# A decoder layer on one core: cross scores of two heads on the upper and lower half of the array, and output weight loads at the roundings

### Which function is being tuned?

```python
x = layernorm(x + attn(x, Wqkv, Wo))               # 16 heads of 128, 2 kv heads, rotary, softcap 30, causal
x = layernorm(x + xattn(x, ctx, mask, wq, ..., bo))
x = layernorm(x + ffn(x, Wr, br, W1, W2))           # 16 blocks of 64, top 4 by router, gelu

def xattn(x, cond, mask, ...):                      # 16 heads of 16 channels
    q = w8a8_linear(x, wq, bq)                      # rows quantised to 8-bit integers
    k = cond @ wk.T + bk
    v = cond @ wv.T + bv
    scores = einsum('bhnd,bhld->bhnl', q, k) * inv_sqrt_d + mask
    o = einsum('bhnl,bhld->bhnd', softmax(scores), v)
    return w8a8_linear(o, wo, bo)
```

### What was edited?

Cross scores: the zeros and the second copy in `qS` go. One copy over all 128 partitions replaces two copies over 64 each, and each score product takes 64 rows: head m = 0 on partitions 0 to 63, m = 1 on partitions 64 to 127, in turn, into two banks. `qS` holds two quads alternately (g % 2), so its writer waits for the scores of quad g - 2 instead of g - 1. The memset of `qS` on GpSimd goes. Output weights: in the first sequence the load for pair n + 3 is issued at the store of pair n, where it was issued at the projection of pair n. `ORDER` is another string with the same operations.

```diff
-CONSTS = 13
+CONSTS = 12
@@
 ORDER = (
-    "rrrrrmsmrmssrrmrrmsmmrssmsmrmmmmmmmrmssrrrmmmmmmcsssmmmmmccmmmmrrmcccccmmmcmrcmmrsrmcccssmcmmmrmmsmssrxmm"
...
+    "rrrrrmsmrmssrrmrsrmmmmrsssmrmmmsrsmmmmmrrmmmmmmmmmrsssmmcmmrmmccmmmmrrcccmcccmmrrcsssmmmmmccrmmsrcssxmmmr"
...
@@
-            for j in range(WO_SLOTS):
+            for j in range(WO_FLAT):
                 load_wo(0, j)
@@
                 elif kind == "wo":
                     store_wo(i)
-                elif kind == "proj" and b * PAIRS + i + WO_SLOTS < B * PAIRS:
+                    if i + WO_FLAT < PAIRS:
+                        load_wo(0, i + WO_FLAT)
+                elif kind == "proj" and PAIRS <= b * PAIRS + i + WO_SLOTS < B * PAIRS:
                     load_wo(*divmod(b * PAIRS + i + WO_SLOTS, PAIRS))
@@
                 ps = [claim("xscore", b, g, t, m) for m in range(2)]
                 wait_for(pe, "k_T", b, g)
-                wait_for(pe, "q_T", b, 2 * g + 1, t)
-                if b == 0:
-                    pe.wait_ge(consts_set, CONSTS)
-                for m in range(2):
-                    for m2 in range(2):
-                        ins = mm(ps[m][:, m2 * T:(m2 + 1) * T], qS[:, t, m2, m, :], kS[:, g, m2, :],
-                                 start=True, stop=True)
-                    ins.then_inc(filled, 1)
+                wait_for(pe, "q_T", b, g, t)
+                for m2 in range(2):
+                    for m in range(2):
+                        r = slice(64 * m, 64 * m + 64)
+                        ins = mm(ps[m][:, m2 * T:(m2 + 1) * T], qS[r, t, g % 2, m2, :], kS[r, g, m2, :], start=True, stop=True)
+                        if m2:
+                            ins.then_inc(filled, 1)
@@
             def turn_q(b, g, t):
 
-                wait_filled(act, "xscore", *((b, g - 1) if g else (b - 1, QUADS - 1)), t, 1)
-                if b == 0:
-                    act.wait_ge(consts_set, CONSTS)
-                for m in range(2):
-                    r = slice(64 * m, 64 * m + 64)
-                    evacuate(qS[r, t, :, m, :], bank("turn_q", b, g, t)[r, 0:2 * P].rearrange("p (a q) -> p a q", a=2),
-                             "turn_q", b, g, t, "q_T")
+                wait_filled(act, "xscore", *((b, g - 2) if g >= 2 else (b - 1, g + QUADS - 2)), t, 1)
+                evacuate(qS[:, t, g % 2].rearrange("p a q -> p (a q)"), bank("turn_q", b, g, t)[:, 0:2 * P],
+                         "turn_q", b, g, t, "q_T")
@@
-                g.memset(qS[:].bitcast(F32), 0.0).then_inc(consts_set, 1)
```

More of the change, by code:

```diff
@@ L147 @@
 ORDER = (
-    "rrrrrmsmrmssrrmrrmsmmrssmsmrmmmmmmmrmssrrrmmmmmmcsssmmmmmccmmmmrrmcccccmmmcmrcmmrsrmcccssmcmmmrmmsmssrxmm"
[L149 to L152, removed]
+    "rrrrrmsmrmssrrmrsrmmmmrsssmrmmmsrsmmmmmrrmmmmmmmmmrsssmmcmmrmmccmmmmrrcccmcccmmrrcsssmmmmmccrmmsrcssxmmmr"
+    "mrrmmssmmsmmmymmmmcyssxysmmmmxymmmmmmmxmxrxxmxxyyrrxxyyxxxyyxmmyxmyyxxxyrrmymsssyxxxyyryyxmrmsmxyxmsysmmr"
+    "rrxyccmmmmmmxxcssssmycccyxmmsyxmmmysmmmxyrmmmyxmmmrxyrnmmyxxxyyrrymyxxxxyxxynyxmyyxxxymmyyxxxmmssyysryyxr"
+    "mmyysxmmyssxyynxccyxnnnnxyymmmsssnxccccyxmmmmyxmmmmmxrxyxxxynxynxxxyxxryxxxxyymyxxxyyyxymyyyxyyxmmysynxss"
+    "yxmcmmyymmmmmcymmymmmnnncncnccmyyxxyxnyxyxnynxxxyxxxyyxxxxyyxxyyyyxxyyyyxxxyyynxyxynxnnxynyxnynnnnnnnnnnn"
     "nnnnnn")
@@ L183 @@
 PER_TILE = {"ln1": 5, "rstd1": 1, "ln2": 6, "ln3": 5, "rstd2": 1, "rstd3": 1, "y1_bias": 1, "quant_y": 6, "quant_o": 6, "y_T": 1,
-            "query": 4, "q_T": 2 * QUADS, "xmasked": 4 * QUADS, "xexp": 4 * QUADS, "probs_T_even": QUADS,
+            "query": 4, "q_T": QUADS, "xmasked": 4 * QUADS, "xexp": 4 * QUADS, "probs_T_even": QUADS,
             "probs_T_odd": QUADS, "xout": QUADS, "xattn": 2, "o_T": 1, "z_T": 2, "z_lo": 1, "route": 10,
@@ L342, in released @@
                 "mix": ("attn", i), "turn": ("attn_T", 2 * i + 1), "ctx": ("kv", 4 * i + 1), "turn_x": ("y_T", 0),
-                "query": ("query", 0), "turn_k": ("k_T", i), "turn_q": ("q_T", 2 * i + 1),
+                "query": ("query", 0), "turn_k": ("k_T", i), "turn_q": ("q_T", i),
                 "xscore": ("xmasked", 4 * i + 2 * k + 1),
@@ L1332, in constants @@
                 g.memset(best[:, :, 0:8 - TOPK], -1.0).then_inc(consts_set, 1)
-                g.memset(qS[:].bitcast(F32), 0.0).then_inc(consts_set, 1)
                 g.memset(keep[:], 0.0).then_inc(consts_set, 1)
-                pool.wait_ge(consts_set, 10)
+                pool.wait_ge(consts_set, 9)
                 select(identb_s[:], [[-1, P]], 0, 1, ALU.is_equal)
                 select(pick_s[:], [[P, HT], [1, P]], 0, -BLK, ALU.is_ge)
-                pool.wait_ge(consts_set, 12)
+                pool.wait_ge(consts_set, 11)
                 select(pick_s[:], [[-P, HT], [-1, P]], BLK - 1, BLK, ALU.is_ge)
```

### Where does the old version spend its time?

The page is one execution under the profiler, slowest core; times in us unless marked ns, Lnnn a source line. Parts: engine busy times, 40 slices in busy tenths (PEclk is TensorE's granted clock), DMA queues, the critical chain, the costliest instruction groups (busy, mean ns, idle before and its releaser), DMA issues.

```text
span 398.4 us, 9013 instructions
## 1 busy us (share of the span) xinstructions
PE 376.6 (95%) x3038; PEld 322.9 (81%) x3038; DVE 299.9 (75%) x900; ACT 247.2 (62%) x526; POOL 148.8 (37%) x173
## 2 busy tenths in 40 slices
PE   7989998999999999998999999999999988899893
PEld 6768886878899988787998896888888877679783
DVE  2998998758778687878887888897888687777603
ACT  1666545644676984555579847598983439984230
POOL 6598545546824604245553122142113321000101
PEclk9999999999999999999999999999999999999999
DMA  7981554644335433033444110130123000000000
GB/s 266 369 294 44 171 169 149 199 150 91 119 107 134 129 112 81 26 107 128 129 143 132 30 54 28 41 105 9 62 81 100 8 2 20 8 3 2 26 2 26
DMA packets 21404, 38.42 MB, mean 96 GB/s; under 512 B 2544, under 2 KB 12144, under 8 KB 21360
## 3 DMA queue, kind: packets, MB, share of 16 engines
q1 hardware_dynamic: 20272, 36.80, 29.8%
q10 hardware_dynamic: 1088, 1.05, 0.8%
HBM read 25.52 MB, written 5.24 MB: 77 GB/s over the span
## 4 chain that ended last, share of the span: by engine, by line
PE 74%; DVE 7%; DMA 5%; ACT 4%; POOL 4%; issue 3%; SPq 1%; POOLq 0%; DVEq 0%; ACTq 0%
PE bank L479 10%; PE acc L585 9%; PE bank L671 7%; PE bank L552 5%; PE bank L732 5%; PE bank L529 5%; PE bank L752 5%; PE bank L683 4%; PE bank L660 4%; PE bank L611 4%; PE bank L566 3%; PE bank L555 3%; DMA rope_s<-rope_t 2%; PE bank L537 2%; DMA xs<-in_wo 2%
## 5 line engine op out<-in xcount | busy, mean ns | idle before, releaser
L914 ACT ACTIVATE xs<-xs,xneg 128x256 f32<-128x256 f32 x128 | 54.4, 500 | 9.1 <-DVE xneg L1191 8.8
L1359 POOL TENSOR_TENSOR a_lo<-a_flat,a_hi 128x512 fp32r<-128x512 f32 x32 | 41.6, 1302 | 26.7 <-ACT a_flat L829 26.7
L1377 POOL TENSOR_TENSOR small<-small,half 128x1 f32<-128x1 f32 x24 | 13.2, 550 | 101.6 <-DVE small L1077 101.6
L585 PE MATMUL acc<-wo_s,a_hi 128*128 128x256 f32 x256 | 49.8, 293 | 0.7 <-POOL a_lo L1359 0.6
L1191 DVE CUSTOM_DVE_ANT_0 xs<-bank,mask_s 128x256 f32<-128x256 f32 x128 | 46.3, 419 | 3.0 <-PE bank L660 2.7
L1348 POOL TENSOR_TENSOR q_T<-q_T,rope_s 128x512 f32<-128x512 f32 x24 | 30.8, 1285 | 45.6 <-DMA rope_s<-rope_t 45.4
L552 PE MATMUL bank<-v_s,p_near 128*128 128x129 f32 x256 | 41.7, 277 | 2.8 <-POOL p_far L1366 1.8
L585 PEld LDWEIGHTS acc<-wo_s,a_hi 128*128 128x128 f32 x256 | 39.3, 189 | 4.0 <-POOL a_lo L1359 2.8
L552 PEld LDWEIGHTS bank<-v_s,p_near 128*128 128x128 f32 x256 | 35.2, 191 | 6.7 <-issue 4.8
L479 PE MATMUL bank<-x_hi,wqkv_hi 128*128 128x256 f32 x124 | 37.6, 304 | 0.2 <-DVE q_T L1047 0.2
L585 PE MATMUL acc<-wo_s,a_lo 128*128 128x256 f32 x128 | 35.9, 281 | 0.0
(11 more groups left out here) (169 smaller groups left out, 999.0 us busy)
## 6 DMA issues: line engine op xcount, KB each, us to landing
wo_s<-wo_parts SPq DMA_DIRECT2D x24, 512.0 KB, 3.4
rope_s<-rope_t SPq DMA_DIRECT2D x54, 128.0 KB, 2.3
wo_parts<-wo_s SPq DMA_DIRECT2D x8, 512.0 KB, 3.7
xs<-in_wo SPq DMA_DIRECT2D x8, 256.0 KB, 5.7
stage<-in_wqkv SPq DMA_DIRECT2D x2, 512.0 KB, 6.3
xp_T<-in_wqkv SPq DMA_DIRECT2D x2, 512.0 KB, 8.0
y<-in_x SPq DMA_DIRECT2D x4, 256.0 KB, 3.0
ctx_s<-in_ctxT SPq DMA_DIRECT2D x4, 256.0 KB, 2.8
```

The lines of the kernel that those rows point to most:

```text
L585: ins = mm(acc[:, t, :], a[x], wo_s[:, slot, w, m, :], start=(j == 0 and t == 0 and m == 0 and p == 0), stop=(j == PAIRS - 1 and m == 1 an ...
L914: activation(xs[:, t, m, m2, :], xs[:, t, m, m2, :], ACT.Exp, bias=xneg[:, t, m, m2:m2 + 1], scale=-1.0)\
L1359: g.tensor_tensor(a_lo[:, j % 2], a_flat[:, j % 2], a_hi[:, j % 2].bitcast(F32), ALU.subtract)\
```

### What were the times without the change?

| | before |
|---|---|
| time, median of 3 runs | 398.35 us (396.69 to 400.66) |
| profiled execution, own time | 400.16 us |
| its span | 398.4 us |
| TensorE matmul busy (PE) | 376.6 us, 95% |
| TensorE weight load busy (PEld) | 322.9 us, 81% |
| VectorE busy (DVE) | 299.9 us, 75% |
| ScalarE busy (ACT) | 247.2 us, 62% |
| GpSimd busy (POOL) | 148.8 us, 37% |
| TensorE granted clock | full in all slices but the end |

### What was predicted before the run?

The prediction took TensorE to bound the kernel nearly everywhere. From 398.35 us it took 7 for cross scores on halves, 0.5 for ScalarE's copies and 0.5 for output weight loads: about 390.4 us, range 384 to 398.5.

### Did it help?

Run time went down by 1.2%.

| | before | after |
|---|---|---|
| time, median of 6 runs each | 397.88 us (396.57 to 400.66) | 392.92 us (392.39 to 394.29) |
| ratio, 95% interval | | 0.9879 (0.9851 to 0.9908) |
| span of the profiled execution | 398.4 us | 392.5 us |
| PE busy | 376.6 us | 374.3 us |
| ACT busy | 247.2 us | 231.3 us |

What follows compares the result with a forecast made beforehand.

Steps and rivals of the forecast that it cites:

- The main term of its sum: Cross scores: products on the two halves overlap, giving back 8.6 us over 32 groups, of which 7 us were counted.
- TensorE bounds the kernel nearly everywhere, so what is taken from it counts nearly in full, and what is taken from ScalarE counts little.: Whole kernel: TensorE matmuls busy 376.6 of 398.4 us, almost never idle from 120 to 320 us; ScalarE 62% busy.
- a loss to take off its gain: At the start and between 320 and 360 us TensorE idles some 5 us, so 8.6 us was counted as 7.
- The halves of the array give back 32 x 0.27 = 8.6 us.: Cross scores: each of 32 groups shrinks from about 0.56 us to about 0.28 us as both halves work together.
- 0.28 less two turns of 0.12: Cross score group on halves: two turns of about 0.12 us and a rest for entering and leaving, about 0.28 us.
- The estimate of 36 ns apiece: Products on quarters of the array: 512 matmuls of 277 ns make only 18.5 us busy; halves were assumed to behave alike.
- The 0.56 us for a group on the full array: Cross scores before: four products of one quad and tile hold the array about 0.56 us; 32 groups, 18 us.
- ScalarE's halved copies give 0.5 us.: Query copies: 32 in place of 64 of 363 ns, 11.6 us less, on the path only in the last sequence.
- The earlier output weight loads give 0.5 us.: One 6.48 us load on the chain at 40.71 us; earlier issue brings 1 us at most, counted as 0.5.
- a risk: New order adds waits for banks or VectorE, halves do not overlap: about 401.5 us; slower by over 1% given 0.11.

### Why the prediction held in its time and missed in its reasons

The forecast was 390.4 us with a range of 384 to 398.5; the measured time is 392.92 us against 397.88, a ratio of 0.9879 (0.9851 to 0.9908). Direction and range were right. The main term of its sum was not: it expected 7 of its 8 us from the products on halves, which are worth about 1 by count. That waits it had hardly counted made up for it, and brought the time within 2.5 us of the forecast, is luck.

**Main cause.** The kernel is faster because waits of TensorE are gone, and they went because three parts act together: a new order of operations that puts more work ahead, output weight loads that are early enough for this order, and one copy of the queries in place of two, so that ScalarE keeps up with it. The sum of TensorE's gaps over 0.4 us fell from 20.0 to 13.2 us, 4.0 us of it in the first 100 us and 3.4 us between 320 and 365 us. The first of these two is the work of the order with the early loads: with these two parts alone the gaps of the first 100 us are 3.3 us. The second needs the order and the single copy: from 320 to 365 us the gaps are 5.3 us with the old order and 5.6 with two copies, where the changed kernel has 3.1. But then TensorE pays 24.5 us around the cross scores (their products and the waits ahead of and between them), where it paid 19.5 before, and the gain is lost again; with the single copy and the products on halves it pays 16.6. Taking one part away from the changed kernel (392.9 us) costs the whole gain each time: with the old order it took 400.2 us (ratio to before 1.0069), with the late loads 403.6 us (1.0129), with two copies again 399.3 us (1.0023). Nor is a part enough alone, where it was run: the early loads alone took 397.6 us (1.0023), halves and single copy alone 399.7 us (1.0064). The order by itself was not run; with the early loads, but padded products and two copies, it took 400.4 us (1.0076). And of the cross scores' part it is the copies that count, not the halves.

**"TensorE bounds the kernel nearly everywhere, so what is taken from it counts nearly in full, and what is taken from ScalarE counts little."** The first part holds, 95% busy. The rest was the wrong guide: a busy share of 95% left some 20 us of gaps, and these gaps were where the gain was to be had. The prediction had looked at them only as a loss to take off its gain.

**"The halves of the array give back 32 x 0.27 = 8.6 us." This is the step that failed.** Its premise was right: products on the two halves start 3 ns apart and run at the same time. The Trainium skill, "TensorE: Matmul & The Clock Gate", Part 3 on packing small matmuls, says that small products on distinct row groups run concurrently, starting some 4 ns apart; the trace agrees, with 3. What was mis-sized is the change from the full array to the halves and back. It was put at 0.04 us per group (0.28 less two turns of 0.12) and measured 0.29: a lone group (the four score products of one quad of heads and one tile) costs 527 ns in place of 479, and two groups in a row 765 in place of 958. The changed kernel has 14 lone groups and 9 pairs, so the gain is 1.1 us by count. The whole kernel's time doesn't resolve even that: with each product over all 128 rows, all else as changed, it was 394.4 us, a ratio of 0.9886 (0.9855 to 0.9917) against 0.9879. The Trainium skill, "TensorEngine Tiling (Array Packing)", Tiling Modes, Key Properties, says that changing the tiling mode drains TensorE. The trace is in line with that: the first half weight load begins 201 ns after the start of the last full matmul, where the next full matmul would have started after 109 ns.

The trace of the kernel before held this cost already. The products on quarters come 16 or 32 in a row; the first starts 203 ns after the full matmul ahead of it, and the next full matmul 203 ns after the last (medians). The estimate of 36 ns apiece took only the rate inside such a run. The 0.56 us for a group on the full array was read too long as well: it counts from a first start that comes 27 ns after the transpose ahead, while the group adds 0.48 us.

**"ScalarE's halved copies give 0.5 us."** Wrong by a factor of ten. 32 instructions of about 363 ns are missing. Put back alone, they make the kernel 1.4% slower (1.0023 over 0.9879), over 5 us; TensorE waits for them in the open for 3.4 us, and pays 5.9 us more around the scores in all. ScalarE is busy only 59% of the time, but in some quads the scores follow closely behind the copy that they need: with two copies 10 of the 32 groups start 0.15 us or less behind their own copy, with one copy 5. In the old order the single copy was run only together with the halves, and the two were worth nothing (1.0064).

**"The earlier output weight loads give 0.5 us."** Near enough for the old order, where they gave nothing that can be measured (1.0023, 0.9996 to 1.0051). In the new order they are a condition: without them the kernel is 2.5% slower (1.0129 over 0.9879), since ScalarE stands for 5.9, 4.2 and 7.5 us at roundings. TensorE idles for 3.8 us at a stretch, and behind that it has the lower clock for 3.4 us.

**The order itself** had no term in the sum. It came in only as a risk, and it is the part that the other two serve: by 100 us TensorE has done 625 matmuls, 588 before; with the late loads it had done 568.

**What stays open.** Why halves and single copy alone came out 0.6% slower: around the scores TensorE paid less there than before (17.7 against 19.5 us). Whether the order gains something without the early loads in the old form of the cross scores wasn't tried. Nor is it shown which letters of the order remove the early waits. The second buffer of the queries was not tried alone either; in the fixed order each transpose of queries stands behind the scores of the quad before it anyway, so that its looser wait should never bind, which is argued from the order and not shown.

### What carries over to other kernels?

Small products on parts of the array pay only in runs: by the 290 ns for the change to the halves and back and 118 ns saved for every two products, some five or six products in a row break even (an estimate; measured are four, which lose 48 ns, and eight, which gain 193), so count how many stand together before counting what overlaps. When a change comes with a new order of operations, its parts can't be priced one by one against the old order: the loads were worth nothing in the old order and 2.5% in the new one, and the single copy, which gained nothing with the halves in the old order, was worth 1.4% in the new one. An engine that is 60% busy can still set the time through one short instruction between two of the bottleneck's, and where all engines follow one order, an early wait of such an engine for a transfer holds up all that stands behind it.

### What did the runs show of the hardware?

- Two matmuls of 64 rows on the two halves of the array, into two banks, start 3 ns apart, and such pairs follow at 115 to 125 ns. Where nothing is waited for, the first pair comes 203 ns after a full matmul of 128 columns, the second pair some 220 ns behind it, and the first full matmul some 206 ns after the last pair.
- Products of 128 columns on quarters of the array show the same change: 203 ns from the full matmul ahead to the first, and 203 ns from the last to the next full one (medians, kernel before).
- A ScalarE copy of 256 elements from a bank takes 362 ns over 128 partitions and 363 over 64.
- An idle time of TensorE of 3.8 us, up to 55.8 us with the late loads, was followed by 3.4 us of the lower of the two clock levels (1.2 GHz). The other runs that reached this stretch without such an idle time kept the full clock in it.
